# GpSimd adds the output bias in the first and last attention phase, and the last expert phase gets more buffers

## The chip, the core and the metric

The kernel runs on one core of a Trainium2 chip. The metric is the time of one execution on the device in microseconds (us). The core has five engines that run side by side and meet at semaphores: TensorE (PE; the loading of its weights is shown as PEld), VectorE (DVE), ScalarE (ACT), GpSimd (POOL) and SyncE (SP), which here issues most of the transfers. Each engine takes its instructions in the order in which they are written. PE writes to PSUM; GpSimd's work in this kernel is on SBUF only.

## What is computed

The input x holds 64 batches of 64 tokens with 128 features, 4096 tokens in all, in float32. Four pairs of layers follow each other; every layer is added to x:

```
x = x + L0_xattn(ctx, layernorm(x)) ;  x = x + L0_ffn(layernorm(x))
x = x + L1_xattn(layernorm(x), ctx) ;  x = x + L1_ffn(layernorm(x))
x = x + L2_xattn(layernorm(x), ctx) ;  x = x + L2_ffn(layernorm(x))
x = x + L3_xattn(layernorm(x), ctx) ;  x = x + L3_ffn(layernorm(x))

L0_xattn ends in   concat([tgt, tgt_update]) @ W_out.T + b_out
L3_xattn ends in   out @ w_proj.T + b_proj
L3_ffn:   expert = argmax(softmax(tokens @ Wr + br));  h = relu(x @ W1[expert] + b1[expert])
          y = (h @ W2[expert] + b2[expert]) * probability of the expert
```

The change touches the two biases b_out and b_proj, and the buffers of the experts' phases of L0 and L3 (the ones with one weight matrix in and one out, called plain here; L1 and L2 are gated and use other code).

## The kernel before

The 4096 tokens are 32 tiles of 128 tokens (TILES), four tiles are a group (GT). The eight layers are eight phases, one after the other, with names that the profile shows as prefixes: l0a (attention), l0f (experts), l1a, l1f, l2d, l2f, l3a, l3f. x stays in SBUF the whole time (shown as `carried`).

**Attention phases l0a and l3a.** A software pipeline over the tiles, written out by hand for each engine as a loop over j from -4 to 32 or 33. In step j PE turns the probabilities of tile j (`turn_p`), makes the scores of tile j+1, projects tile j+3, weighs the values of tile j and ends tile j-1 with `final`: the output's products into `y_ps`. DVE begins its step j with `update(j-2)`, which waits for `final`, adds `y_ps` to x (`add_to_x`, line 1282) and takes its statistics; then come `norm(j+5)` (x normed into xn, waits for POOL's `rstd`), `arrive` of a later tile, `soften(j+1)` (the minimum of the scores), the copies of the projections and `scale_o(j)`. POOL's step j is `rstd_out` of the tile that has just arrived (lines 544 and 547), in l3a two gathers of the answers of the layer before (line 516), then `step_pool(j-1)`: the scatters of rows to their expert's slots (line 251; two in each step of a stretch that follows the end of a unit of 8 tiles), and in each odd step `rows_out`, two tiles normed for the router (line 241). PE turns these rows inside `final`, ahead of its products (`window_pe`, line 262). So POOL's queue sets when PE can go on with that window.

The bias of the output is a product too: `core.top_row` is a matrix with a first row of ones, `b_o` and `b_proj` are matrices with the bias in their first row (lines 1494 and 2683).

**Experts' phases l0f and l3f** (`plain_experts_phase`). Each expert's tokens lie in slots in DRAM; 39 tiles of 128 slots are worked through, in 10 groups of four. Group s of slots is loaded by SP (`load_slots`, lines 161 and 162: a register load and a DMA for each tile) into `xs[s % SLOT_BUFS]`. PE turns group s+1 at the start of group s (`turn_slots`, line 1033), DVE copies it out (`xs_out`, line 1122), DVE copies the weights of tile i+3 to `w_here` (line 1127), PE projects tile i+3 (line 1044) and sums up tile i (lines 1060 and 1062), ACT does the function in between (line 1100). In l3f the rows in `xs` also hold x, the router's odds and the way back, so a buffer is in use until `answers(s)` on DVE (line 1172) has made the result from it; POOL then scatters the four tiles to the output, one indirect DMA each (line 1213). `answers(s-1)` stands in DVE's loop at the second tile of group s. SP's load of group s therefore waits in l3f for

```
if out is not None and s >= SLOT_BUFS:
    sp.wait_ge(done["answered"], at["answered"] + group_end(s - SLOT_BUFS))
```

with SLOT_BUFS = 3: for the answers of group s-3. In l0f, during 10 tiles from the ninth on, DVE has a further piece of work for a later phase in each tile (`plugs.piece`).

Of the kernel before, what the change touches and what calls it, by code (L numbers as in the profile page):

```python
# [135 lines left out]
SLOT_BUFS = 3  # L136
GATHER_BUFS = 4
# [831 lines left out]
PLAIN_HIDDEN = 4  # L969


def plain_experts_phase(core, cfg, io, loaded, out=None, lens=None):
# [8 lines left out]
    words = chunks * P  # L981
    done, at = core.expert_signals.done, core.expert_signals.at()
    stored = list(core.stored_before)
    slot_loads = list(core.slot_loads_before)
    route_steps = [0]

    with ExitStack() as local:  # L987
# [7 lines left out]
        odds = sb("odds", [P, SLOT_BUFS, GT, NE]) if out is not None else None  # L995
# [11 lines left out]
        w_here = sb("w_here", [P, PLAIN_HIDDEN, words])  # L1007
# [11 lines left out]
        def slots_there(s):  # L1019
            return slot_loads[s % SLOT_BUFS] + (s // SLOT_BUFS * GT + group_end(s) - s * GT) * 16  # L1020
# [4 lines left out]
        def _(pe):  # L1025
            mmul = nc.tensor.matmul

            def turn_slots(s):
                n = min(GT, tiles - s * GT)
                pe.wait_ge(core.slots_in[s % SLOT_BUFS], slots_there(s))  # L1030
                pe.wait_ge(done["xs_ready"], at["xs_ready"] + s - 1)
                for t in range(n):
                    mm = nc.tensor.transpose(x_ps[:, s % 2, t * P:(t + 1) * P], xs[:, s % SLOT_BUFS, t, normed],  # L1033
# [3 lines left out]
            def project(i):  # L1037
# [5 lines left out]
                for c in range(chunks):  # L1043
                    mm = mmul(h_ps[:, i % PLAIN_HIDDEN, c * P:(c + 1) * P],  # L1044
                              w_here[:, i % PLAIN_HIDDEN, c * P:(c + 1) * P],
# [32 lines left out]
        def _(act_eng):  # L1078
# [9 lines left out]
            def odds_of(s):  # L1088
                act_eng.wait_ge(done["gap_ready"], at["gap_ready"] + s + 1)
                to = odds[:, s % SLOT_BUFS, 0:group_end(s) - s * GT, :]  # L1090
# [24 lines left out]
        def _(dve):  # L1115
# [8 lines left out]
            def weights(i):  # L1124
                dve.wait_ge(done["projected"], at["projected"] + i - PLAIN_HIDDEN + 1)
                begin = nc.vector.value_load(core.owner_in[0:1, i:i + 1], min_val=0, max_val=(NE - 1) * words)  # L1126
                V.tensor_copy(w_here[:, i % PLAIN_HIDDEN, :], io["w_in"][:, bass.ds(begin, words)])\  # L1127
# [25 lines left out]
            def gaps(s):  # L1153
                dve.wait_ge(core.slots_in[s % SLOT_BUFS], slots_there(s))
                n, b = group_end(s) - s * GT, s % SLOT_BUFS
# [4 lines left out]
            def answers(s):  # L1160

                n, b = group_end(s) - s * GT, s % SLOT_BUFS
                if s >= 2:
                    dve.wait_ge(core.out_sent[s % 2], s // 2 * GT * 16)
# [18 lines left out]
            xs_out(0)  # L1183
            biases(link, GT, tiles)
# [21 lines left out]
        def _(pool):  # L1206
            if out is None:
                return
            for i in range(tiles):
# [5 lines left out]
                                             oob_is_err=False).then_inc(core.out_sent[s % 2], 16)  # L1215
# [1936 lines left out]
```

## Time and profile before

| what | us |
|---|---|
| median of 3 runs | 1686.64 (1682.18 to 1687.12) |
| the profiled execution, its own time | 1681.1 |
| its span in the trace | 1679.3 |
| PE busy | 1368.5 (81%) |
| DVE busy | 1071.5 (64%) |
| ACT busy | 762.0 (45%) |
| POOL busy | 633.8 (38%) |
| mean granted clock of TensorE, of full speed | 0.903 |

The shares are means over eight phases with different limits. The profile's slices show PE at 9 tenths or more in most slices, and at 2 to 7 tenths where a phase ends or begins and in the last phase. By the lines' first and last start, l0a ends at about 190 us, l0f runs from about 203 to 301, l3a from about 1265 to 1566 and l3f from about 1575 to the end.

### The profile page before, as it was taken

To read this page: it belongs to the slowest core of one execution; us is meant where nothing else is said; L and a number is where in the kernel's file an instruction comes from. 1 tells how busy PE (TensorE), PEld (TensorE's weight loads), DVE (VectorE), ACT (ScalarE), POOL (GpSimd) and SP (SyncE) were. 2 spreads that over 40 slices of the span, in tenths; PEclk is the share of its full clock that TensorE was granted. 3 is DMA by queue.
4 is the path that set the end of the run, shared out by engine and by line. 5 is a ranking of instruction groups with operands and counts; after the bars stand their busy time and mean duration, and the time that the engine had idled before them with its cause. 6 is when DMAs were issued, how large, how long until landed. Compare 5 with 4: busy or idle time off the path is not lost. (4 is left out here: it accounts for less than half of the span.)

```text
span 1679.3 us, 47977 instructions
## 1 busy us (share of the span) xinstructions
PE 1368.5 (81%) x16850; PEld 1144.5 (68%) x16850; DVE 1071.5 (64%) x3213; ACT 762.0 (45%) x2095; POOL 633.8 (38%) x861
## 2 busy tenths in 40 slices
PE   5999499699999999998599953534992999998465
PEld 4877389577777787776389733534991777777454
DVE  5888553366667667766467477753554899986433
ACT  3655155244444444443146425412441888886121
POOL 2455500413232442513500267572006456543344
PEclk9999699899999999999699975756996999998698
DMA  9940111344433400000123253111322211110231
GB/s 335 377 155 16 40 50 50 114 180 172 172 153 144 156 22 20 30 5 14 34 78 103 70 150 106 59 52 59 94 80 61 86 39 49 45 46 27 81 81 50
DMA packets 122329, 153.49 MB, mean 91 GB/s; under 512 B 24415, under 2 KB 106339, under 8 KB 116593
## 3 DMA queue, kind: packets, MB, share of 16 engines
q1 hardware_dynamic: 106480, 121.77, 21.7%
q0 software_dynamic: 13024, 27.46, 5.4%
q8 instruction: 142, 2.33, 0.6%
q10 hardware_dynamic: 2592, 1.20, 0.3%
q14 instruction: 91, 0.74, 0.1%
HBM read 68.28 MB, written 82.53 MB: 90 GB/s over the span
## 5 line engine op out<-in xcount | busy, mean ns | idle before, releaser
L251 POOL DMA_INDIRECT slots<-carried,dest x160 | 156.8, 980 | 62.3 <-issue 44.8
L1828 PEld LDWEIGHTS l1a_t_ps<-l1a_ctx,s_l1a_w_k 128*128 128x128 f32 x1024 | 118.4, 194 | 25.1 <-issue 25.1
L1828 PE MATMUL l1a_t_ps<-l1a_ctx,s_l1a_w_k 128*128 128x128 f32 x1024 | 124.3, 281 | 0.0
L1818 PE MATMUL l1a_vo_ps<-s_l1a_w_v,l1a_ctx 128*64 128x512 f32 x512 | 116.9, 599 | 0.0
L516 POOL DMA_INDIRECT l3a_y_back<-answers,back x64 | 64.2, 1003 | 135.6 <-DMA answers<-y_sb 119.5
L2727 ACT ACTIVATE l3a_probs<-l3a_s_ps,l3a_least 128x128 f32<-128x128 f32 x384 | 102.3, 406 | 2.0 <-DVE l3a_least L2801 1.9
L1927 ACT ACTIVATE l1a_kt<-l1a_t_ps,s_l1a_null_k 128x512 f32<-128x512 f32 x64 | 44.0, 687 | 129.3 <-PE l1a_t_ps L1828 129.3
L241 POOL TENSOR_SCALAR carried<-carried,mean_var,rstd 128x128 f32<-128x128 f32 x96 | 84.2, 884 | 5.2
L2619 PEld LDWEIGHTS l3a_t_ps<-ident,l3a_probs 128*128 128x128 f32 x512 | 60.6, 149 | 36.2 <-issue 21.0
L2720 ACT ACTIVATE l3a_pt<-l3a_t_ps 128x512 f32<-128x512 f32 x128 | 71.2, 607 | 27.2 <-PE l3a_t_ps L2619 26.5
L2801 DVE TENSOR_REDUCE l3a_least<-l3a_s_ps 128x8 f32<-128x1024 f32 x64 | 74.8, 1210 | 8.9 <-PE l3a_s_ps L2632 8.8
L2619 PE MATMUL l3a_t_ps<-ident,l3a_probs 128*128 128x128 f32 x512 | 74.2, 291 | 6.2 <-DVE l3a_v_all L2817 5.3
L681 PE MATMUL l2f_h_ps<-l2f_xs_t,l2f_w_here 128*128 128x128 f32 x568 | 76.8, 280 | 0.7 <-DVE l2f_w_here L818 0.7
L1818 PEld LDWEIGHTS l1a_vo_ps<-s_l1a_w_v,l1a_ctx 128*64 128x64 f32 x512 | 33.9, 137 | 60.0 <-issue 60.0
L681 PEld LDWEIGHTS l2f_h_ps<-l2f_xs_t,l2f_w_here 128*128 128x128 f32 x568 | 70.8, 197 | 1.1 <-ACT l2f_xs_t L746 1.1
L1969 POOL TENSOR_SCALAR l1a_y_var<-l1a_y_mv 128x1 f32<-128x1 f32 x32 | 7.3, 229 | 163.3 <-DVE l1a_y_mv L2043 163.2
L2041 DVE BATCH_NORM_STATS2 l1a_y_stats<-l1a_y_ps 128x6 f32<-128x128 f32 x32 | 9.5, 298 | 90.8 <-PE l1a_y_ps L1864 90.8
L1864 PE MATMUL l1a_y_ps<-s_l1a_w_o,l1a_ot 128*128 128x128 f32 x512 | 64.7, 280 | 3.2 <-DVE l1a_y_sb L2052 3.2
L2673 PE MATMUL l3a_o_ps<-l3a_v_all,l3a_pt 128*64 128x9 f32 x2048 | 66.4, 205 | 1.1 <-ACT l3a_pt L2720 1.1
L2673 PEld LDWEIGHTS l3a_o_ps<-l3a_v_all,l3a_pt 128*64 128x64 f32 x2048 | 63.5, 140 | 5.1 <-issue 1.6
L1100 ACT ACTIVATE l3f_hid_t<-l3f_h_ps,l3f_bias 128x128 f32<-128x128 f32 x78 | 24.4, 363 | 91.9 <-PE l3f_h_ps L1044 91.9
L921 POOL DMA_INDIRECT l1f_y_back<-answers,back x24 | 22.8, 951 | 113.9 <-DMA answers<-y_sb 106.9
(465 smaller groups left out, 3854.5 us busy)
## 6 DMA issues: line engine op xcount, KB each, us to landing
last_slots<-l1a_zeros SPq DMA_DIRECT2D x33, 1064.0 KB
slots<-l0a_zeros SPq DMA_DIRECT2D x8, 2112.0 KB, 13.6
xs<-slots SPq DMA_DIRECT2D x181, 64.0 KB
answers<-y_sb SPq DMA_DIRECT2D x43, 256.0 KB, 2.4
xs<-last_slots SPq DMA_DIRECT2D x39, 133.0 KB
l0a_ctx<-in_ctx_t SPq DMA_DIRECT2D x32, 128.0 KB, 7.0
l1a_ctx<-in_ctx_t SPq DMA_DIRECT2D x32, 128.0 KB
l2d_ctx<-in_ctx_tok SPq DMA_DIRECT2D x8, 512.0 KB, 5.5
```

The costliest lines, as they stand in the source:

```text
L241: ins = core.nc.gpsimd.tensor_scalar(self.rows[:, b, t, :], core.x[:, i, :], core.mean_var[:, i, 0:1], core.rstd[:, i:i + 1], ALU.subtract ...
L251: core.nc.gpsimd.indirect_dma_start(core.table[:, :], bass.IndirectOffsetOnAxis(ap=core.dest[:, k, i:i + 1], axis=0), self.sent_rows[:, i, ...
L516: core.nc.gpsimd.indirect_dma_start(self.y_back[:, i % Y_BUFS, k, :], None, core.answers[0:self.cfg.tiles * P, :], bass.IndirectOffsetOnAx ...
L681: mm = mmul(h_ps[:, bank, c * P:(c + 1) * P], w_here[:, r % HIDDEN, c * P:(c + 1) * P], xs_t[:, s % 2, t * P:(t + 1) * P], start=True, sto ...
L1818: mm = mmul(vo_ps[h * S:(h + 1) * S, b, :, :], ctx_sb[:, i % SLOTS, half, b * S:(b + 1) * S], io["w_v"][:, half, h * 512:(h + 1) * 512], s ...
L1828: mm = mmul(bank_of("keys", i, half)[:, c * P:(c + 1) * P], io["w_k"][:, part, col:col + P], ctx_sb[:, i % SLOTS, part, :], start=(part == ...
L1864: mm = mmul(y, ot[:, i % 2, h, m, :], io["w_o"][:, h * HALF + m, :], start=(h + m == 0), stop=(h * HALF + m == PAIRS1 - 1))
L2619: mm = nc.tensor.transpose(t_ps[:, r % 2, h * P:(h + 1) * P], probs[:, r * BANK_HEADS + h, :], core.ident[:, :])
L2673: mm = mmul(o_view[b * S:(b + 1) * S, h, :], pt[:, h, b * S:(b + 1) * S], v_all[:, j % SLOTS, b, h, :], start=True, stop=True)
L2720: A.activation(pt[:, heads_of(r), :], t_ps[:, r % 2, :], ACT.Copy).then_inc(done["pt_ready"], 1)
L2727: ins = A.activation(probs[:, n, :], s_ps[:, r, h, :], ACT.Exp, scale=-1.0, bias=least[:, n:n + 1])
L2801: V.tensor_reduce(least[:, 8 * n:8 * n + 8], s_ps[:, banks, :, :].rearrange("p r h k -> p (r h) k"), AX, ALU.min).then_inc(done["lowest"], 1)
```

## The change

1. In l0a and l3a the product of the bias is gone from PE's `final`. POOL adds the bias to x instead, in place, three tiles ahead (`add_bias`, step j adds to tile j+3, after `rstd_out` and the gathers and before the scatters and rows), once DVE has normed that tile. DVE's `update` waits for it (`biased`). The bias arrays hold the bias in all 128 partitions.
2. In l3f `xs` has 5 buffers for 3 (LAST_SLOT_BUFS); l0f keeps 3.
3. In l0f and l3f `w_here` has 6 buffers for 4 (PLAIN_WEIGHTS), and DVE copies weights 5 tiles ahead for 3; two of these copies now stand ahead of the long `biases` at the start.
4. Two semaphores (`last_cleared`, `out_sent`) are taken over by others that count the same kind of thing (`slots_cleared`, `gathered`).

```diff
+LAST_SLOT_BUFS = 5
+PLAIN_WEIGHTS = 6
...
             def weights(i):
-                dve.wait_ge(done["projected"], at["projected"] + i - PLAIN_HIDDEN + 1)
+                dve.wait_ge(done["projected"], at["projected"] + i - PLAIN_WEIGHTS + 1)
...
             xs_out(0)
+            for i in range(PLAIN_HIDDEN - 1, PLAIN_WEIGHTS - 1):
+                weights(i)
             biases(link, GT, tiles)
...
             for i in range(tiles):
-                if i + PLAIN_HIDDEN - 1 < tiles:
-                    weights(i + PLAIN_HIDDEN - 1)
+                if i + PLAIN_WEIGHTS - 1 < tiles:
+                    weights(i + PLAIN_WEIGHTS - 1)
...
             def load(s):
-                sp.wait_ge(done["xs_turned"], at["xs_turned"] + s - SLOT_BUFS + 1)
-                if out is not None and s >= SLOT_BUFS:
-                    sp.wait_ge(done["answered"], at["answered"] + group_end(s - SLOT_BUFS))
+                sp.wait_ge(done["xs_turned"], at["xs_turned"] + s - bufs + 1)
+                if out is not None and s >= bufs:
+                    sp.wait_ge(done["answered"], at["answered"] + group_end(s - bufs))
...
+def add_bias(core, pool, i, bias):
+
+    done, at = core.attention_signals.done, core.attention_signals.at()
+    pool.wait_ge(done["normed"], at["normed"] + i + 1)
+    core.nc.gpsimd.tensor_tensor(core.x[:, i, :], core.x[:, i, :], bias, ALU.add).then_inc(done["biased"], 1)
...
                 mmul(y_ps[:, 0:D], xt[:, i % XT_BUFS0, :], io["w_o"][:, 0, :], start=True, stop=False)
-                mmul(y_ps[:, 0:D], core.top_row[:, :], io["b_o"], start=False, stop=False)
                 mmul(y_ps[:, 0:D], ot[:, :], io["w_o"][:, 1, :], start=False, stop=True).then_inc(done["final"], 1)
...
+                if j == -3:
+                    for s, v in loaded:
+                        pool.wait_ge(s, v)
+                if tile(j + 3):
+                    add_bias(core, pool, j + 3, io["b_o"])
...
                 dve.wait_ge(done["final"], at["final"] + i + 1)
                 if i < dispatch.FIRST_LATE:
                     dispatch.window_dve(dve, i)
+                dve.wait_ge(done["biased"], at["biased"] + i + 1)
                 add_to_x(core, Link(dve, done["add_step"], at["add_step"] + i * ADD_STEPS), i, y_ps[:, 0:D], stats)
...
-                mmul(y_ps[:, 0:D], ot[:, :], io["w_proj"], start=True, stop=False)
-                mmul(y_ps[:, 0:D], core.top_row[:, :], io["b_proj"], start=False, stop=True).then_inc(done["final"], 1)
+                mmul(y_ps[:, 0:D], ot[:, :], io["w_proj"], start=True, stop=True)\
+                    .then_inc(done["final"], 1)
...
+                core.slot_bufs = LAST_SLOT_BUFS if cfg.times_prob else SLOT_BUFS
+                core.xs = both.enter_context(nc.sbuf_tensor(f"xs_{p}", [P, core.slot_bufs, GT, core.table.shape[1]], F32))
...
-    out["l0a_b_o"] = np.zeros((P, D), np.float32)
-    out["l0a_b_o"][0] = a["L0_xattn_b_out"]
+    out["l0a_b_o"] = everywhere(a["L0_xattn_b_out"])
```

How the instructions stand on POOL in l0a, in the stretch in which the first unit's rows are scattered. L251 are the scatters, L225 to L241 make the rows that PE turns. Before:

```order
L544 TENSOR_SCALAR l0a_arrival_var<-mean_var 128x1 [waits dispatch_arrived]
L547 TENSOR_TENSOR rstd<-l0a_arrival_var,minus_half 128x1 [waits dispatch_arrived_var]
L251 DMA slots<-carried,dest 33792x128 [waits dispatch_rows_ready,dispatch_placed] x2
L225 TENSOR_SCALAR l0a_route_var<-mean_var 128x2 [waits attention_updated]
L228 TENSOR_TENSOR rstd<-l0a_route_var,minus_half 128x2 [waits dispatch_row_var]
L241 TENSOR_SCALAR carried<-carried,mean_var,rstd 128x128 [waits scattered_7,dispatch_row_rstd]
```

The same place of the changed kernel (the lines of the code are one further down):

```order
L545 TENSOR_SCALAR l0a_arrival_var<-mean_var 128x1 [waits dispatch_arrived]
L548 TENSOR_TENSOR rstd<-l0a_arrival_var,minus_half 128x1 [waits dispatch_arrived_var]
L1287 TENSOR_TENSOR carried<-carried,s_l0a_b_o 128x128 [waits attention_normed]
L252 DMA slots<-carried,dest 33792x128 [waits dispatch_rows_ready,dispatch_placed] x2
L226 TENSOR_SCALAR l0a_route_var<-mean_var 128x2 [waits attention_updated]
L229 TENSOR_TENSOR rstd<-l0a_route_var,minus_half 128x2 [waits dispatch_row_var]
L242 TENSOR_SCALAR carried<-carried,mean_var,rstd 128x128 [waits scattered_7,dispatch_row_rstd]
```

L1287, the addition of the bias, stands ahead of the scatters and so ahead of the rows that PE waits for; there is one in each step.

SP's queue in l3f, where the last load of group 2 ends and the first of group 3 begins (a load is a register load of the row, two small register steps and the DMA). Before:

```order
L161 TENSOR_LOAD slot_rows
L161 ISA x2
L162 ISA
L162 DMA xs<-last_slots 128x266
L161 TENSOR_LOAD slot_rows [waits experts_answered,experts_xs_turned]
```

After:

```order
L162 TENSOR_LOAD slot_rows
L162 ISA x2
L163 ISA
L163 DMA xs<-last_slots 128x266
L162 TENSOR_LOAD slot_rows [waits experts_xs_turned]
```

The loads of groups 3 and 4 no longer wait for answers; the first that does is that of group 5, and it waits for the answers of group 0, as group 3 did before.

DVE's queue at the start of l3f, from the copy of group 0 on (L1122, after it L1125; L1127, after it L1130, copies a tile's weights; L1126 and L1129 are its register load). Before:

```order
L1122 COPY l3f_xs_t<-l3f_x_ps 128x512 [waits experts_projected,experts_xs_turned]
L1133 TENSOR_TENSOR l3f_past<-s_starts,ends 128x280
L1135 TENSOR_TENSOR l3f_owned<-l3f_past 128x35x6 [waits experts_route_step]
L1137 TENSOR_SCALAR l3f_owned<-l3f_past 128x35 [waits experts_route_step]
L1138 COPY l3f_owned<-l3f_past 128x35 [waits experts_route_step]
```

After:

```order
L1125 COPY l3f_xs_t<-l3f_x_ps 128x512 [waits experts_projected,experts_xs_turned]
L1129 TENSOR_LOAD owner_in [waits experts_projected]
L1129 ISA x2
L1130 ISA
L1130 COPY l3f_w_here<-w_in 128x256
L1129 TENSOR_LOAD owner_in [waits experts_projected]
L1129 ISA x2
L1130 ISA
L1130 COPY l3f_w_here<-w_in 128x256
L1136 TENSOR_TENSOR l3f_past<-s_starts,ends 128x280
L1138 TENSOR_TENSOR l3f_owned<-l3f_past 128x35x6 [waits experts_route_step]
```

Two copies of weights have moved ahead of the biases of the tiles from group 1 on, and with these ahead of what follows them, the copy of group 1 among it. l0f begins in the same way.

No transfer is moved past another in SP's queue; only the waits in front of them differ.

## Rows read from the trace of the kernel before

**Rows 1.** Windows: busy time of each engine, granted clock (PEclk), DMA share, GB/s

```profile
core 0: us, PE busy (x) PEld busy (x) DVE busy (x) ACT busy (x) POOL busy (x), PEclk, DMA share, GB/s
...
45.00:190.00 145.00, 130.11 (x2315) 110.11 (x2315) 116.12 (x460) 77.13 (x297) 83.87 (x133) 0.97 0.44 155
...
1310.00:1560.00 250.00, 233.59 (x3424) 185.43 (x3424) 213.79 (x572) 196.51 (x603) 127.08 (x179) 0.93 0.18 50
...
1577.00:1679.00 102.00, 65.15 (x425) 58.47 (x425) 36.80 (x135) 25.52 (x88) 38.55 (x39) 0.87 0.25 68
...
1588.53:1658.35 69.82, 47.23 (x310) 42.31 (x309) 24.66 (x91) 18.38 (x64) 27.75 (x28) 0.90 0.29 77
```

**Rows 2.** Waits in l3f: total us, times, longest

```profile
DVE l3f_xs_t L1122 <- PE l3f_x_ps L1033: 36.2, 9, 5.4
...
PE l3f_x_ps L1033 <- DMA xs<-last_slots: 15.5, 7, 2.9
...
PE l3f_h_ps L1044 <- DVE l3f_w_here L1127: 6.9, 8, 1.1
```

**Rows 3.** Timeline in l3f, one round of a load: start, duration, engine

```profile
1621.47 1.13 DVE L1172 SCALAR_TENSOR_TENSOR y_sb<-l3f_y_ps,l3f_share,xs 128x128 f32<-128x128 f32 x4
...
1623.39 3.63 SPq L162 DMA_DIRECT2D xs<-last_slots  x4
...
1629.11 0.66 PE L1033 MATMUL l3f_x_ps<-ident,xs 128*128 128x128 f32 x4 [2.19 <-DMA xs<-last_slots]
```

**Rows 4.** Timeline in l3f: turns of groups 2 and 9, a wait for weights

```profile
1588.53 0.60 PE L1033 MATMUL l3f_x_ps<-ident,xs 128*128 128x128 f32 x4
...
1593.11 0.68 PE L1044 MATMUL l3f_h_ps<-l3f_xs_t,l3f_w_here 128*128 128x128 f32 x4 [1.07 <-DVE l3f_w_here L1127]
...
1658.35 0.55 PE L1033 MATMUL l3f_x_ps<-ident,xs 128*128 128x128 f32 x3 [1.01 <-DMA xs<-last_slots]
```

**Rows 5.** Lines in l3f: busy us, mean ns, idle before

```profile
L1213 POOL DMA_INDIRECT out<-y_sb,l3f_to_row x39 | 38.6, 989 | 70.6 <-DVE y_sb L1172 61.8 <-issue 8.5 <-DVE l3f_to_row L1165 0.3
...
L1127 DVE COPY l3f_w_here<-w_in 128x256 f32 x39 | 12.6, 322 | 15.9 <-issue 6.8 <-DVE y_sb L1172 6.0 <-PE l3f_h_ps L1044 3.0
```

**Rows 6.** Timeline in l3f: answers of groups 0 and 7, last scatter

```profile
1590.61 1.13 DVE L1172 SCALAR_TENSOR_TENSOR y_sb<-l3f_y_ps,l3f_share,xs 128x128 f32<-128x128 f32 x4
...
1660.38 1.13 DVE L1172 SCALAR_TENSOR_TENSOR y_sb<-l3f_y_ps,l3f_share,xs 128x128 f32<-128x128 f32 x4
...
1674.85 0.98 POOL L1213 DMA_INDIRECT out<-y_sb,l3f_to_row  x1 [0.30 <-issue]
```

**Rows 7.** Waits in l0f

```profile
PE l0f_h_ps L1044 <- DVE l0f_w_here L1127: 4.9, 7, 1.3
```

**Rows 8.** Timeline of PE in l0a: the bias product and the next

```profile
67.84 0.39 PE L1494 MATMUL l0a_y_ps<-s_l0a_b_o,top_row 128*128 128x128 f32 x2
68.06 0.39 PE L1495 MATMUL l0a_y_ps<-s_l0a_w_o,l0a_ot 128*128 128x128 f32 x2
```

**Rows 9.** Tile l3a_y_ps: idle until this instruction (us, times)

```profile
  PE l3a_y_ps L2683: 6.7, 18
```

**Rows 10.** Waits in l0a

```profile
PE l0a_y_ps L262 <- POOL carried L241: 3.1, 4, 0.8
PEld l0a_t_ps L1428 <- ACT l0a_probs L1544: 2.8, 11, 0.3
```

**Rows 11.** Timeline in l0a, POOL and PE: start and end of the burst

```profile
100.06 0.24 POOL L544 TENSOR_SCALAR l0a_arrival_var<-mean_var 128x1 f32<-128x1 f32 x1 [1.66 <-DVE mean_var L538]
...
114.44 1.60 POOL L241 TENSOR_SCALAR carried<-carried,mean_var,rstd 128x128 f32<-128x128 f32 x2
...
116.29 0.41 PE L262 MATMUL l0a_y_ps<-ident,carried 128*128 128x128 f32 x2 [0.77 <-POOL carried L241]
```

**Rows 12.** Lines of POOL over the whole span

```profile
L241 POOL TENSOR_SCALAR carried<-carried,mean_var,rstd 128x128 f32<-128x128 f32 x96 | 84.2, 884 | 5.2
...
L544 POOL TENSOR_SCALAR l0a_arrival_var<-mean_var 128x1 f32<-128x1 f32 x32 | 7.3, 229 | 70.6 <-DVE mean_var L538 70.5
```

**Rows 13.** Timeline of DVE while l3a fills

```profile
1295.12 0.35 DVE L2794 TENSOR_SCALAR l3a_xn<-carried,mean_var,rstd 128x128 f32<-128x128 f32 x1 [0.60 <-POOL rstd L547]
```

More of the change, by code:

```diff
@@ L994, in plain_experts_phase @@
         hits = sb("hits", [P, TILES, NE])
-        odds = sb("odds", [P, SLOT_BUFS, GT, NE]) if out is not None else None
+        odds = sb("odds", [P, bufs, GT, NE]) if out is not None else None
         odds_sum = sb("odds_sum", [P, GT]) if out is not None else None
@@ L1006, in plain_experts_phase @@
         xs_t = sb("xs_t", [P, 2, GN])
-        w_here = sb("w_here", [P, PLAIN_HIDDEN, words])
+        w_here = sb("w_here", [P, PLAIN_WEIGHTS, words])
         hid_t = sb("hid_t", [P, PLAIN_HIDDEN, words])
@@ L1219, in load @@
             def load(s):
-                sp.wait_ge(done["xs_turned"], at["xs_turned"] + s - SLOT_BUFS + 1)
-                if out is not None and s >= SLOT_BUFS:
-                    sp.wait_ge(done["answered"], at["answered"] + group_end(s - SLOT_BUFS))
+                sp.wait_ge(done["xs_turned"], at["xs_turned"] + s - bufs + 1)
+                if out is not None and s >= bufs:
+                    sp.wait_ge(done["answered"], at["answered"] + group_end(s - bufs))
                 for k in range(s * GT, min((s + 1) * GT, tiles)):
                     load_slots(core, sp, k)
-            for s in range(1, min(SLOT_BUFS, groups)):
+            for s in range(1, min(bufs, groups)):
                 load(s)
@@ L1230, in _ @@
             for s in range(groups):
-                if s + SLOT_BUFS < groups:
-                    load(s + SLOT_BUFS)
+                if s + bufs < groups:
+                    load(s + bufs)
                 if out is not None:
@@ L1243, in _ @@
             for b in range(2):
-                sp.wait_ge(core.out_sent[b], sum(16 for i in range(tiles) if i // GT % 2 == b))
+                sp.wait_ge(core.gathered[b], sent[b] + sum(16 for i in range(tiles) if i // GT % 2 == b))
     if plugs:
@@ L1251, in plain_experts_phase @@
     for s in range(groups):
-        core.slot_loads_before[s % SLOT_BUFS] += min(GT, tiles - s * GT) * 16
+        core.slot_loads_before[s % bufs] += min(GT, tiles - s * GT) * 16
     core.expert_signals.phase_ends({
@@ L1292 @@
             "cleared", "soft_step", "o_step", "add_step", "k_ready", "y_stats", "y_step"),
-    "Pool": ("pool_var", "y_rstd"),
+    "Pool": ("pool_var", "y_rstd", "biased"),
 }
@@ L1780, in _ @@
                         clear_last(k)
-            sp.wait_ge(core.last_cleared, LAST_CLEAR * 16)
+            sp.wait_ge(core.slots_cleared, (NE + LAST_CLEAR) * 16)
         @block.tensor
@@ L2781, in _ @@
                     arrivals.gather(pool, j + AHEAD3 + Y_BUFS)
+                if j == -3:
+                    for s, v in loaded:
+                        pool.wait_ge(s, v)
+                if tile(j + 3):
+                    add_bias(core, pool, j + 3, io["b_proj"])
                 if tile(j - 1):
@@ L2841, in update @@
                     dispatch.window_dve(dve, i)
+                dve.wait_ge(done["biased"], at["biased"] + i + 1)
                 add_to_x(core, Link(dve, done["add_step"], at["add_step"] + i * ADD_STEPS), i, y_ps[:, 0:D], stats)
@@ L2917, in program @@
         core.stored_before = [0, 0]
-        core.slots_in = [ctx.enter_context(nc.semaphore(f"slots_in_{b}")) for b in range(SLOT_BUFS)]
-        core.slot_loads_before = [0] * SLOT_BUFS
+        core.slots_in = [ctx.enter_context(nc.semaphore(f"slots_in_{b}")) for b in range(LAST_SLOT_BUFS)]
+        core.slot_loads_before = [0] * LAST_SLOT_BUFS
         core.gathered = [ctx.enter_context(nc.semaphore(f"gathered_{b}")) for b in range(Y_BUFS)]
@@ L2924, in program @@
         core.last_slots = nc.dram_tensor("last_slots", (NE * REGION, CARRIED), F32).ap()
-        core.last_cleared = ctx.enter_context(nc.semaphore("last_cleared"))
-        core.out_sent = [ctx.enter_context(nc.semaphore(f"out_sent_{b}")) for b in range(2)]
         io = {}
```

39 lines of the change are left out of this document (19 added, 20 removed).

## The prediction

> **What bounds the kernel now.** I read the busy time by windows first, phase by phase, then the waits inside the four phases that the change touches, then their timelines. In l0a and l3a PE is busy for 130.11 of 145 us and 233.59 of 250 us [rows 1], so both phases run at PE's pace with DVE close behind (116.12 and 213.79). In l3f it is another matter: PE is busy for 65.15 of 102 us, POOL for 38.55, DVE for 36.80. No engine fills that phase; something goes round in a circle. The waits name it: PE waits seven times, 15.5 us in all, for the loads of `xs`, and DVE waits 36.2 us for PE to turn what was loaded [rows 2]. The timeline shows one round [rows 3]: the answers of one group end at 1622.60, SP then issues four loads in 3.63 us, the last lands, and PE turns at 1629.11, 6.5 us after the answers. The next answers stand in DVE's queue behind the copy of what was just turned, so each group of four tiles needs one such round trip in its period. From the turn of group 2 to that of group 9 there are 69.82 us [rows 1, 4], 9.97 us for each of seven groups. The reader should see that this is the time of a circle (answers, issue, landing, turn, copy, answers) and no engine's own.
>
> **The change part by part.**
>
> *Five buffers for xs, in l3f.* The load of group s now waits for the answers of group s-5, not s-3: two periods earlier. Groups 1 to 4 are asked for at the start; four issues take 3.63 us plus the wait and register load in front of the first, about 4.5 us for a group, less than a period, so SP keeps up and a load lands two periods ahead of its turn. The wait of 15.5 us goes. What is late next? Seven groups have 47.23 us of PE's busy time at a mean clock of 0.90 [rows 1]; at full clock that is about 47.23 x 0.90 / 7 = 6.1 us for a group. POOL needs four scatters of 0.989 us with 0.30 us between them [rows 5, 6], 5.16 us. DVE has 24.66 / 7 = 3.5 us of busy time, and its gaps of register loads beside. So PE is next, at 6.1 us, and POOL just behind. I take 6.1: seven groups save 7 x (9.97 - 6.1) = 27 us. The bounds: only the 15.5 us of waits for loads go (the period stays 7.8 us because waits in sequence take their place), or the groups come at POOL's 5.16 us, which saves 69.82 - 36.1 = 33.7 us. The tail is unchanged: from the answers of group 7 at 1660.38 POOL has eleven scatters back to back to 1675.83 and the last has to land [rows 6]; that stays behind group 7's answers whatever the period. Counted from the front, answers of group 0 at 1590.61 plus 39 scatters of 1.29 us is 1641, so POOL's own chain allows an end no earlier than about 1645, in line with the larger bound.
>
> *Six buffers for w_here.* In l3f PE waited 6.9 us for weights [rows 2], such as 1.07 us when DVE was busy with four answers [rows 4]. With copies five tiles ahead this is covered by two more tiles of PE's work; it is needed for the 6.1 us above and not counted again. In l0f the same wait is 4.9 us in seven places [rows 7], from the tiles with the extra piece of DVE's work. Two more tiles in advance cover about that much, but the first 0.7 us lies at the start, where the new order delays something else: two copies, each 0.32 us [rows 5] plus a register load of about as much, now stand ahead of the biases and of the second `xs_out`. So l0f gains 4.2 us (bounds 0 and 4.9), and in l3f the start loses 0.6 us (bounds 0 and 1.4).
>
> *The bias product.* From one product's start to the next there are 0.22 us [rows 8]: 32 tiles in two phases, 7.1 us each at most. In l0a PE already waits in 11 tiles for the exponentials of the next tile [rows 10], a chain that doesn't pass through `final`, so part of the gain becomes a longer wait there; I take 0.15 us for 26 tiles, -3.9 us. In l3a the two engines are nearly even: DVE waits 6.7 us in 18 places for `final` [rows 9], and no more than that can reach it; beyond it DVE itself binds. I take -4 us (bounds 0 and -6.7).
>
> *The addition on POOL.* No row shows this operation. The nearest is POOL's other pass over 128x128, 0.80 us (two in 1.60) [rows 11], 0.884 in the mean; below, the 128x1 operation at 0.229 us shows the fixed part [rows 12]. I take 0.8. Cover: in most steps POOL idles for more than that, waiting for the next tile to arrive, and the addition hides there. The cover is gone where scatters stand in the queue. In l0a POOL works without a pause from 100.06 to 116.04, three steps, and at the end of it PE waits 0.77 us for its rows [rows 11]; there are four such waits [rows 10], two in each of two bursts. Behind the scatters and rows stand three additions by then, so each burst ends 3 x 0.8 = 2.4 us later and PE with it: +4.8 us for two. Queued behind PE's wait there is the whole rest of the tile. The third burst comes when the additions are over. In l3a POOL has gathers as well, but its period is longer (250 us for some 32 tiles against 145 [rows 1]), and PE has no such wait there in the trace; I count nothing for its bursts. While l3a fills, POOL is the pace: DVE waits for `rstd` at 1295.12 [rows 13], and one addition now stands ahead of that one: +0.8 us; later ones find DVE busy.
>
> The Trainium skill has a price for the addition ("GPSIMD Engine Reference", section 3, Performance versus the Vector engine: two inputs share one read port, some 2.6 cycles for an element at 1.2 GHz). By it, an estimate, 128 elements are 0.28 us on top of a fixed part, about 0.5 us together; the sum would then be 2 us better. No row here shows it.
>
> *The added wait of DVE* (`biased`): the addition for tile i is issued two of DVE's steps before it is wanted. POOL lags by less than one step even at the end of a burst, so it costs nothing; if POOL lagged by two steps, everything in `update` and behind it would stop.
>
> **The sum.** -27 + 0.6 (l3f) - 4.2 (l0f) - 4 + 0.8 (l3a) - 3.9 + 4.8 (l0a) = -33 us. Against the profiled execution's own 1681.1 us that is 1648. That execution lies 5.5 us under the median of the three runs shown and near the lowest; I add half of it: 1651 us.
>
> **The rivals.**
> - *Only the waits for loads go.* Something else in sequence holds l3f at 7.8 us a group: DVE's register loads in front of each copy (6.8 us of idle in 39 copies [rows 5]) and its pauses after the answers. For it speaks that PE never ran at 6.1 us here for long. Against it, nothing in the circle is left but queues with spare time. Gain 15.5 + 6 us: 1662.
> - *POOL is the pace of l3f*, 5.16 us: gain about 40 in all, 1644.
> - *No change.* The load would wait for something else than the answers, such as the transfers' own speed. Rows 3 speak against it: issue comes right behind the answers. 1684.
> - *Slower: the addition is dear.* POOL's steps in l0a are 83.87 us busy in 145 [rows 1], and with the 0.3 us around its DMAs it has about 1 us to spare in a tile of 4.6 us (145 us for some 31 tiles). An addition above 1 us makes POOL the pace of l0a, above some 1.3 us that of l3a's gathering half. The gain of 33 + 5 us elsewhere is used up when 32 x (B - 1.0) + 20 x (B - 1.3) reaches 38, at B = 1.9 us; at 2.2 us the kernel takes about 1700 us. B would be 2.4 times the nearest row. The skill's page names a mechanism that points this way (section 1, Specifications: GpSimd's way into SBUF is shared with DVE where DVE reads two inputs from SBUF or runs in a 2-port mode); no row here shows DVE slowed by an addition on POOL.
>
> **How the numbers follow.** Forecast (l3f at 5.5 to 7 us a group) 0.74, POOL's pace 0.08, only the waits 0.11, no change 0.03, slower 0.04. A measurement of this kernel tells a change from none at about 0.3%, 5 us. The first three are faster: 0.93. The range holds them all from POOL's pace with a cheaper addition (1640) to the waits alone (1664), and leaves out about one in ten.
>
> **What would show it.** Right: the turns of groups 3 to 9 come 5.5 to 6.5 us apart with no wait for `last_slots`; POOL's scatters nearly touch; the granted clock in l3f rises to about 1. In l0f PE's wait for `w_here` is near zero. L1494 and L2683 are gone, the new POOL operation takes 0.5 to 0.9 us, and in l0a two waits of PE for POOL's rows grow to 2 us and more. Wrong: a wait for `biased` on DVE, a turn that still waits for a DMA, or an addition over 1 us.

## The result, and the profile after

The changed kernel takes 1645.61 us in the median of 4 runs (1640.4 to 1648.24), the kernel before beside it 1686.88 (1682.18 to 1689.21): ratio 0.9755, 95% interval 0.9723 to 0.9787. The forecast was 1651 with a range of 1640 to 1664. The profiled execution took 1646.36 us, its span is 1644.6, 34.7 us less than before. The medians lie 41.3 us apart, and in a later session, `after_again` below, 32.7; so the size of the gain is known to some 4 us either way. One execution of `w6_only` below, 1778.61 us at a granted clock of 0.78, was in a slower state of the device and is left out of its median.

Phase by phase, from the first and last starts of the same instructions in both traces:

| stretch | before | after | difference |
|---|---|---|---|
| l0a, sixth turn of POOL's rows to the fifteenth | 84.2 | 89.4 | +5.2 |
| l0f, first projection to last bias product | 92.3 | 90.1 | -2.2 |
| end of l0f to end of l2f | 962.1 | 965.3 | +3.2 |
| end of l2f to l3a's first product with `w_proj` | 53.9 | 54.1 | +0.2 |
| l3a, first to last product with `w_proj` | 232.9 | 227.8 | -5.1 |
| l3f, first turn to last scatter | 99.8 | 67.6 | -32.2 |

The +3.2 us in code that the change doesn't touch is chance: the same stretch took 961.8 to 964.0 us in the twelve traces of the experiments, and 961.8 in the one that is the changed kernel again (`after_again`). l0a begins when its first loads have landed, 44.4 to 50.4 us into the trace at its first turn of rows, and is compared from the sixth turn on for that reason.

l3f after, against the last two windows of [rows 1]. Windows of the whole phase, and of the stretch from the turn of group 2 to the last one:

```profile
core 0: us, PE busy (x) PEld busy (x) DVE busy (x) ACT busy (x) POOL busy (x), PEclk, DMA share, GB/s
...
1575.00:1646.00 71.00, 54.56 (x425) 52.24 (x425) 36.58 (x134) 25.53 (x88) 38.34 (x39) 0.86 0.36 97
...
1586.00:1624.00 38.00, 37.79 (x318) 36.45 (x317) 24.34 (x90) 18.67 (x65) 25.35 (x26) 1.00 0.47 129
```

The timeline of PE there, two turns of slots, and of POOL behind them:

```profile
1586.20 0.60 PE L1036 MATMUL l3f_x_ps<-ident,xs 128*128 128x128 f32 x4
1591.42 0.60 PE L1036 MATMUL l3f_x_ps<-ident,xs 128*128 128x128 f32 x4
...
1592.11 0.98 POOL L1218 DMA_INDIRECT out<-y_sb,l3f_to_row  x1 [0.30 <-issue]
1593.39 0.98 POOL L1218 DMA_INDIRECT out<-y_sb,l3f_to_row  x1 [0.30 <-issue]
1594.82 0.98 POOL L1218 DMA_INDIRECT out<-y_sb,l3f_to_row  x1 [0.44 <-DVE y_sb L1175]
```

PE is busy in 37.79 of 38 us at full clock. The turns come 5.22 to 5.58 us apart, where they came 9.97 apart on average [rows 4]; from the turn of group 2 to that of group 9 it is 37.24 us for 69.82, 5.32 for a group in the mean. POOL pauses for 0.30 us between scatters and once a group for 0.44 (0.63 and 0.96 in two groups): it loses 0.14 us to DVE in most groups. That it waits for DVE there can be read from a distance that stays the same: the first scatter of groups 1 to 7 starts 0.85 us after the end of DVE's first answer, in the changed kernel and before the change alike, where POOL had been idle for 3 to 6 us. Two groups of the changed kernel:

```profile
1604.37 1.13 DVE L1175 SCALAR_TENSOR_TENSOR y_sb<-l3f_y_ps,l3f_share,xs 128x128 f32<-128x128 f32 x4
1605.57 0.98 POOL L1218 DMA_INDIRECT out<-y_sb,l3f_to_row  x1 [0.44 <-DVE y_sb L1175]
...
1609.65 1.13 DVE L1175 SCALAR_TENSOR_TENSOR y_sb<-l3f_y_ps,l3f_share,xs 128x128 f32<-128x128 f32 x4
1610.86 0.98 POOL L1218 DMA_INDIRECT out<-y_sb,l3f_to_row  x1 [0.44 <-DVE y_sb L1175]
```

The waits of [rows 2] for loads and for weights are gone; what PE still waits for is the first copy of `xs_t`, and one wait of DVE is new, for scatters that free `y_sb`, near the end, where POOL's queue binds anyway:

```profile
PE l3f_h_ps L1047 <- DVE l3f_xs_t L1125: 3.5, 1, 3.5
...
DVE l3f_to_row L1168 <- DMA out<-y_sb,l3f_to_row: 4.2, 2, 3.2
```

l0a after: the new operation (count, then duration in ns as least/median/largest), and PE's waits (total, times, longest), against [rows 10]:

```profile
L1287 POOL TENSOR_TENSOR carried<-carried,s_l0a_b_o x32: 408/430/458, 15.2 to 160.2; 128x128 f32<-128x128 f32 x32
L1287 POOL TENSOR_TENSOR carried<-carried,s_l3a_b_proj x32: 409/434/485, 1296.4 to 1511.7; 128x128 f32<-128x128 f32 x32
...
PE l0a_y_ps L263 <- POOL carried L242: 6.8, 4, 2.1
```

Windows of 2 us around the second of these four waits (PE's turn at 113.79, after 1.98 us of waiting):

```profile
109.00:111.00 2.00, 1.94 (x50) 1.57 (x52) 1.87 (x8) 1.45 (x5) 1.66 (x3) 1.00 0.14 41
111.00:113.00 2.00, 0.81 (x30) 0.69 (x24) 1.51 (x6) 1.42 (x7) 1.81 (x4) 1.00 0.10 33
113.00:115.00 2.00, 1.21 (x10) 1.08 (x10) 0.54 (x2) 0.00 (x0) 1.68 (x4) 1.00 0.00 0
115.00:117.00 2.00, 2.00 (x38) 1.66 (x38) 1.90 (x9) 0.91 (x3) 0.31 (x2) 0.56 0.03 8
117.00:119.00 2.00, 2.00 (x33) 1.78 (x31) 0.21 (x2) 1.86 (x10) 1.82 (x4) 0.59 0.00 0
119.00:121.00 2.00, 2.00 (x40) 1.79 (x44) 1.92 (x8) 0.11 (x1) 1.59 (x2) 1.00 0.00 0
```

The reader should see two things one behind the other. PE stands idle for POOL's rows (0.81 us busy of 2, then 1.21), and just after it the granted clock is 0.56 and 0.59, so mostly at its lower level of 1.2 GHz, in the next 4 us. In the kernel before no window of 8 us from 40 to 176 us is below 1.00; after the change the ones at 112 and 152 are at 0.79.

### The profile page after: what moved, and what is told of

The parts are those of the page before. It is cut to its first block and busy times, and to the rows that moved or that the text cites. A ratio compares the mean times of both kernels' runs of the same rounds, so it can differ in the third digit from the quotient of the medians.

```text
span 1644.6 us, 47794 instructions
## 1 busy us (share of the span) xinstructions
PE 1347.1 (82%) x16722; PEld 1127.7 (69%) x16722; DVE 1069.3 (65%) x3213; ACT 761.4 (46%) x2095; POOL 659.9 (40%) x925
## 5 line engine op out<-in xcount | busy, mean ns | idle before, releaser
L1881 PEld LDWEIGHTS l1a_y_ps<-s_l1a_w_o,l1a_ot 128*128 128x128 f32 x512 | 60.9, 195 | 3.6 <-DVE l1a_y_sb L2069 3.4
```

The lines of the kernel that those rows point to most:

```text
L1881: mm = mmul(y, ot[:, i % 2, h, m, :], io["w_o"][:, h * HALF + m, :], start=(h + m == 0), stop=(h * HALF + m == PAIRS1 - 1))
```

## The experiments

Twelve kernels were run, one of them the changed kernel again. Each is compared with the kernel before on the same chip in the same session; what isn't named is as in the changed kernel. The kernel before took 1682.31 us (23 runs) beside the first four, 1682.04 (9) beside the second four and 1678.4 (9) beside the last four.

**One part at a time.** `xs5_only`, the buffers of `xs` alone, with the bias as a product in l0a and l3a and no `add_bias`:

```diff
-PLAIN_WEIGHTS = 6
+PLAIN_WEIGHTS = 4
```

> Only part 2 of the change: xs has 5 buffers in l3f; w_here keeps 4 buffers and the bias stays a product in l0a and l3a. Theory A (the loads' round trip was the period, PE is next at about 5.3 us a group, the period seen in the changed kernel from 1586 to 1624): seven groups save 7 x (9.97 - 5.5) = 31 us, with DVE's weight copies only three tiles ahead still costing PE about 0.2 us a group, so 1656 (1653 to 1660), and no wait of PE for last_slots. Rival (both kinds of buffers are needed; with w_here at 4 PE waits for weights in most tiles): a period of 6.5 to 7.8 us, 1664 to 1671, with a wait for w_here in l3f above 10 us.

1663.85 us, ratio 0.9900 (0.9876 to 0.9923). The rival holds: the turns are 7.21 to 7.37 us apart (7.28 in the middle), not 5.5. No wait for `last_slots` is left. PE's wait for weights is 7.0 us in seven places, 1.0 a group, yet a group takes 2.0 us more than in the changed kernel. Its timeline shows why, one such place:

```profile
1606.42 0.68 PE L1047 MATMUL l3f_h_ps<-l3f_xs_t,l3f_w_here 128*128 128x128 f32 x4
...
1607.77 0.39 PE L1065 MATMUL l3f_y_ps<-s_l3f_b_out,top_row 128*128 x2
...
1608.57 0.43 DVE L1130 COPY l3f_w_here<-w_in 128x256 f32 x1 [0.74 <-DVE y_sb L1175]
1609.14 0.68 PE L1047 MATMUL l3f_h_ps<-l3f_xs_t,l3f_w_here 128*128 128x128 f32 x4 [0.98 <-DVE l3f_w_here L1130]
...
1609.86 0.62 ACT L1103 ACTIVATE l3f_hid_t<-l3f_h_ps,l3f_bias 128x128 f32<-128x128 f32 x2 [2.09 <-PE l3f_h_ps L1047]
1609.91 0.71 PE L1063 MATMUL l3f_y_ps<-w_out,l3f_hid_t 128*128 x4
...
1610.67 0.61 PE L1047 MATMUL l3f_h_ps<-l3f_xs_t,l3f_w_here 128*128 128x128 f32 x4
```

DVE's copy is late because it stands behind the four answers. The projections of three tiles in a row are 2.72 and 1.53 us apart, where the changed kernel has 1.12 to 1.37 within most groups. Only 0.98 us of this is shown as idle: a product ahead of a gap is counted with the whole time until its result is out (0.28 us, where the next one in a row adds 0.11), and so is each of those that follow the late one in series, PE to ACT and back.

`w6_only`, the buffers of `w_here` alone, the bias a product again:

```diff
-LAST_SLOT_BUFS = 5
+LAST_SLOT_BUFS = 3
```

> Only part 3: w_here has 6 buffers in l0f and l3f; xs keeps 3 in both, the bias stays a product. Theory A: l0f gets 3 us shorter, l3f nothing, since its period is the loads' round trip whatever the weights do: 1683 to 1684, with PE's waits for last_slots in l3f at 15.5 us or more. Rival (the weights' wait was part of the circle in l3f): the 6.9 us go there too, 1677.

1677.49 us, ratio 0.9976 (0.9960 to 0.9992). l0f is 2.5 us shorter (89.8 for 92.3). In l3f the first turn and the last are 83.3 us apart, as before (83.3); the 6.9 us of waits for weights are gone, and the waits for loads have grown from 15.5 to 25.2 us:

```profile
PE l3f_x_ps L1036 <- DMA xs<-last_slots: 25.2, 7, 4.4
```

So the weights alone give l3f next to nothing (0.4 us from first turn to last scatter) and `xs` alone 19.1 us of the 32.2: the rest needs both.

`bias_only`, the addition alone:

```diff
-LAST_SLOT_BUFS = 5
-PLAIN_WEIGHTS = 6
+LAST_SLOT_BUFS = 3
+PLAIN_WEIGHTS = 4
```

> Only part 1: GpSimd adds the bias in l0a and l3a; xs has 3 buffers, w_here 4. Theory A: l3a 5 us shorter, l0a the same within 1 us (some 6 us of products gone, 3.9 us more of waits for POOL's rows, and two stretches of 3 to 4 us at 1.2 GHz behind the two longest of them, 1.7 us each): 1681 to 1682, with a granted clock of about 0.79 in the 8 us that follow the second wait of each burst. Rival (the drop of the clock and the 2.8 us by which l2d came later in the changed kernel belong to that one execution, or to the buffers): no drop here, and l0a 4 us shorter, 1677.

1680.8 us, ratio 0.9998 (0.9982 to 1.0014): nothing that can be measured. l3a is 3.9 us shorter (229.0 for 232.9), l0a from the sixth turn on 2.3 us longer (86.5 for 84.2). The drop of the clock is there (0.80 from 144 to 152, inside the second burst), so it doesn't come from the buffers.

**Where the addition stands.** `bias_late`:

```diff
-                if tile(j + 3):
-                    add_bias(core, pool, j + 3, io["b_o"])
...
                 if tile(j - 1):
                     dispatch.step_pool(pool, j - 1, updated, 2)
+                if tile(j + 3):
+                    add_bias(core, pool, j + 3, io["b_o"])
```

> The changed kernel, but in POOL's step the addition of the bias stands behind the scatters and the rows, not ahead of them, in both phases. Theory A (what the first phase loses comes from additions queued ahead of the rows that PE turns, and from the clock that falls behind the long waits): PE's four waits for POOL's rows in l0a go back from 6.8 us to 3 to 4 us in all, the granted clock stays at 1.00 until l0a's end, l0a is 5 to 7 us shorter than in the changed kernel: 1639 (1637 to 1642). Rival B (additions on POOL slow DVE's and POOL's other work, wherever they stand in the queue): no change against the changed kernel, 1645. Rival C: the addition comes too late now, DVE waits for `biased`, 1650 or more.

1646.44 us, ratio 0.9792 (0.9765 to 0.9819): no gain that the time shows, and PE's four waits still are 6.0 us. That spoke for rival B, but the bursts themselves got shorter (19.8 and 20.3 us for 20.7, in the table below), so the place in the queue does matter. Within a burst POOL never catches up, so the additions of the steps before stay ahead of the rows even so. `defer` takes ten of them out of the bursts:

```diff
+LATE_BIAS = {17: (17, 18), 18: (19, 20, 21), 25: (25, 26), 26: (27, 28, 29)}
...
-                if tile(j + 3):
+                if tile(j + 3) and not DEFERRED_FROM(j + 3):
                     add_bias(core, pool, j + 3, io["b_o"])
...
                     dispatch.step_pool(pool, j - 1, updated, 2)
+                for i in LATE_BIAS.get(j, ()):
+                    add_bias(core, pool, i, io["b_o"])
```

> The changed kernel, with l0a's additions of the steps in which POOL scatters (tiles 17 to 21 and 25 to 29) moved behind the last rows that PE waits for: two after the rows of step 17, three after step 18, the same at 25 and 26. Moving each addition behind its own step's rows (bias_late) had left those of the earlier steps ahead, and PE's waits at 6.0 us. Theory A (additions queued ahead of the rows delay PE, and the clock falls behind its longest waits): PE's waits for POOL's rows in l0a come back to 3 to 3.5 us in all, no window of l0a below a clock of 1.00 before the end, and the stretch of the output's products in l0a, 142.7 us in the kernel before and 145.4 in the changed one, comes to 137 to 140; the time 1639 to 1641. Rival B (the additions slow DVE or POOL's arrivals wherever they stand): 144 to 146 us, 1645.

1643.44 us, ratio 0.9779 (0.9753 to 0.9806). The waits are 4.7 us, not 3 to 3.5, and the output's products still span 143.4 us, not 137 to 140; but from 64 to 176 us no window is at a lower clock (the one from 56 to 64 is, at 0.79), and the table below shows the bursts as short as with the product:

```profile
112.00:120.00 8.00, 6.75 (x127) 5.97 (x128) 6.87 (x27) 5.15 (x21) 6.95 (x11) 1.00 0.15 39
152.00:160.00 8.00, 6.78 (x142) 5.97 (x149) 5.91 (x22) 4.58 (x20) 7.18 (x13) 1.00 0.09 28
```

`l3_bias` leaves l0a as it was:

```diff
                 mmul(y_ps[:, 0:D], xt[:, i % XT_BUFS0, :], io["w_o"][:, 0, :], start=True, stop=False)
+                mmul(y_ps[:, 0:D], core.top_row[:, :], io["b_o"], start=False, stop=False)
...
-                if tile(j + 3):
-                    add_bias(core, pool, j + 3, io["b_o"])
```

> The changed kernel with the bias of l0a as a product again; l3a keeps GpSimd's addition and both kinds of buffers stay. Theory A: l0a's stretch goes back from 145.4 to 142.5 us with a clock of 1.00 and PE's waits for POOL's rows at 3.1 us, everything else stays: 1643 (1641 to 1644). Rival B (the stretch differs from one execution to the next by as much): 1645.6, the same as the changed kernel.

1642.5 us, ratio 0.9771 (0.9749 to 0.9793).

**How dear.** `twice` puts a second addition, of zeros into a tile that nobody reads, ahead of each of l0a's:

```diff
+                    nc.gpsimd.tensor_tensor(spare[:, j % 4, :], zeros[:, 0:D], zeros[:, D:2 * D], ALU.add)
                     add_bias(core, pool, j + 3, io["b_o"])
```

> The changed kernel with a second addition on GpSimd in each of l0a's 32 steps, of zeros into a tile that nobody reads, ahead of the one that counts; so GpSimd's price there is 0.86 us and its queue some 1.0 us longer a step, the price of the prediction's term. Theory A (price times the additions ahead of each burst's rows): PE's waits for POOL's rows in l0a grow from 6 to 7 us to 11 to 14 us, the clock falls behind each, 5 to 8 us more than the changed kernel, 1652. Rival (POOL has enough idle time, only its order in a step matters): 1646 to 1648.

1647.41 us, ratio 0.9813 (0.9783 to 0.9843): the time is the rival's. The added additions take 456 ns each. The waits are 6.7 us in all, no more than in the changed kernel, so the expectation on them missed. The distance between turns is what grew. In us, from one turn of PE's rows to another; the turns are counted from 0 here, so that 5-14 is the sixth to the fifteenth, and the bursts are 5-7 and 9-11:

| kernel | 5-7 | 7-9 | 9-11 | 11-12 | 12-14 | 5-14 |
|---|---|---|---|---|---|---|
| before, `xs5_only`, `w6_only` | 19.5 | 19.3 to 19.4 | 19.5 to 19.6 | 9.3 | 16.5 | 84.2 to 84.3 |
| `l3_bias`, `l3_bias_again` | 19.5 | 19.3 to 19.4 | 19.5 to 19.6 | 9.3 | 16.9 to 17.1 | 84.7 to 84.8 |
| `bias_only` | 20.7 | 19.3 | 20.8 | 9.0 | 16.8 | 86.5 |
| `xs4` | 20.7 | 19.3 | 20.7 | 9.0 | 16.4 | 86.1 |
| `no_b_out` (below) | 20.2 | 19.3 | 20.7 | 9.0 | 17.0 | 86.1 |
| `w5` | 20.7 | 20.7 | 20.9 | 9.0 | 16.8 | 87.9 |
| the changed kernel, `after_again` | 20.7 | 20.7 | 20.7 to 20.9 | 10.3 to 10.4 | 16.8 | 89.3 to 89.4 |
| `bias_late` | 19.8 | 19.5 | 20.3 | 10.3 | 16.4 | 86.3 |
| `twice` | 21.5 | 19.3 | 22.2 | 9.0 | 16.4 | 88.4 |
| `defer` | 19.5 | 19.3 | 19.5 | 8.9 | 16.8 | 84.0 |

One addition in each step makes a burst 1.2 us longer (0.7 once, in `no_b_out`), two 2.0 to 2.7, none inside it nothing. The fall of the clock costs another 1.4 us where it comes behind the burst (7-9: 20.7 for 19.3; 11-12: 10.4 for 9.0). Where it comes inside, it adds next to nothing: of the two bursts of `bias_only` only the second has it, and they take 20.7 and 20.8 us. In `twice` it falls inside the bursts, while PE would have to wait for POOL anyway:

```profile
104.00:112.00 8.00, 6.60 (x92) 5.80 (x93) 4.99 (x19) 3.17 (x13) 7.15 (x13) 0.79 0.50 159
144.00:152.00 8.00, 5.75 (x98) 4.89 (x93) 4.22 (x16) 3.10 (x14) 7.14 (x13) 0.79 0.08 27
```

So the price is read from the distance of turns; a wait's own size mixes POOL's lateness with PE's slower pace.

**How many buffers.** `xs4` has LAST_SLOT_BUFS = 4, `w5` has PLAIN_WEIGHTS = 5.

> The changed kernel with 4 buffers for xs in l3f, not 5. Theory A (answers, issue, landing, turn, copy and answers make a circle of 9.97 us in the kernel before; with one more buffer it spans two groups, 5.0 us for each, just under PE's 5.24): 1646, within 1 us of the changed kernel, with a few short waits for last_slots. Rival (the four issues of a group take SP 4.5 us and the landing varies, so that the fourth buffer leaves nothing to spare): 6 to 6.5 us a group, 1651 to 1655.

1645.25 us, ratio 0.9784 (0.9764 to 0.9805), turns 5.22 to 5.72 us apart, no wait for `last_slots`: the fifth buffer buys nothing.

> The changed kernel with 5 buffers for w_here, not 6. With 4 the turns came 7.28 us apart, with 6 they come 5.24 apart, though PE's wait for the weights was counted as 1.0 us a group only. Theory A (the wait is one stall a group behind the four answers on DVE; a buffer covers one tile of PE, 1.12 us, of a real loss of 2.0): 6.1 us a group, 1652 (1650 to 1654). Rival C (one buffer covers the 1.0 us that is shown): 5.3 us, 1646.

1650.13 us, ratio 0.9812 (0.9787 to 0.9837), turns 6.05 to 6.23 us apart. PE's wait is 0.3 us at each place and the loss 0.8 us a group:

```profile
PE l3f_h_ps L1047 <- DVE l3f_w_here L1130: 1.6, 6, 0.3
```

**What binds l3f now.** `no_b_out` leaves the bias of the last output out of l3f:

```diff
-                mmul(to, core.top_row[:, :], io["b_out"][:, bass.ds(begin, D)], start=False, stop=True)\
-                    .then_inc(done["summed"], 1)
+                if out is None:
+                    mm = mmul(to, core.top_row[:, :], io["b_out"][:, bass.ds(begin, D)], start=False, stop=True)
+                mm.then_inc(done["summed"], 1)
```

> The changed kernel, with the products of the bias b_out left out in l3f alone, so that its answers lack that bias: PE has 36 products for a group of four tiles in place of 44, about 4.3 us in place of 5.24. POOL's four scatters stay at 5.16 us a group. Theory A (PE is the pace of l3f now, POOL 0.08 us behind it): the turns come 5.15 to 5.2 us apart in the middle, the scatters touch, the time is 1644 to 1645. Rival (PE alone is the pace): 4.4 us a group, 1638.

1644.54 us, ratio 0.9795 (0.9765 to 0.9825). The turn of group 3 comes 4.76 us after that of group 2; from there on they are 5.20 to 5.36 us apart: with 36 products for 44, the pace is no faster. PE alone is not the pace, and POOL alone isn't either, since it still pauses once a group for DVE's answers:

```profile
1603.45 0.98 POOL L1219 DMA_INDIRECT out<-y_sb,l3f_to_row  x1 [0.30 <-issue]
1604.87 0.98 POOL L1219 DMA_INDIRECT out<-y_sb,l3f_to_row  x1 [0.44 <-DVE y_sb L1176]
```

PE now waits for the copies of `xs_t` (1.5 us in 6 places), so DVE's queue of register loads, weight copies and answers stands there at about 5.3 us a group as well. DVE's first answers of a group come 5.29 us apart in it from group 2 to 5, and as far apart in `l3_bias`, which has the 44 products. And though PE is shown busy in 37.79 of 38 us in the changed kernel, its 44 products, at 0.11 us each in a row, fill 4.9 us of a group only. That DVE sets the pace is read from waits and distances; no run shortens its queue.

**The changed kernel against the best variant**, side by side, no edit in `after_again`, that of `l3_bias` in the other:

> The changed kernel itself once more, on the chip of the three kernels beside it, since the runs so far compare it with its variants over different chips only through the kernel before: 1645, ratio to the kernel before 0.976 to 0.979. In l0a, from PE's sixth turn of rows to its ninth 29.6 to 31.1 us, from the ninth to the fifteenth 56.4 to 58.4.

1645.74 us (1644.99 to 1648.29), ratio 0.9797 (0.9772 to 0.9822).

> The kernel with the bias of l0a as a product, that of l3a on GpSimd, and both kinds of buffers, again, beside the changed kernel. Theory A (in l0a the additions cost 1 to 2 us at each burst, and take away 0.1 us a tile or less elsewhere): 28.9 us from the sixth turn to the ninth and 55.5 from the ninth to the fifteenth, 2 to 4 us faster than the changed kernel in the same session. Rival (the difference is chance between executions): within 1 us of it.

1642.32 us (1638.92 to 1643.8), ratio 0.9769 (0.9743 to 0.9795). Each of its five runs is faster than each of the five of the changed kernel, 3.4 us between the medians, though the two intervals against the kernel before overlap. The distance of turns from the sixth to the fifteenth says the same by itself, in one trace of each: 84.8 us for 89.3. In these two traces l0f differs too, by 1.6 us (88.5 for 90.1), through a fall of the clock that other kernels with the addition don't have.

## Why the prediction was right, step by step

- **Five buffers for `xs`, -27 us.** Right in mechanism and near in size: -32.6 us from the turn of group 2 to that of group 9, inside the bounds of -15.5 and -33.7. But 5.32 us a group is just under the 5.5 to 7 that the forecast stood for and the 5.5 to 6.5 that were to show it right. The term that was off is PE's "6.1 us for a group". It took PE's busy time of before, 47.23 us for some 310 products, and scaled it by the clock. But a product that stands alone is counted with 0.28 us and one in a row adds 0.11: four in a row take 0.60 us, as the turns in [rows 4] show. `xs5_only` has 41.87 us for 311 products at a clock of 1.00, the changed kernel 37.79 for 318. Counted in a row, 44 products are 4.9 us, and the measured pace is 5.24 at its best. The Trainium skill says at the head of "Perfetto Trace Analysis" that the busy time of matmuls is a bad metric for how close a kernel is to its roofline, because matmuls are pipelined. These rows agree: the busy time of nearly the same products was 47.23 (at a mean clock of 0.90), 41.87 and 37.79 us. I had not used it.
- **The rival "POOL is the pace" (5.16 us).** Its time, 1644, is nearer than the forecast's, but not its reason: POOL still waits for DVE once a group in both the changed kernel and `no_b_out`. By the distances PE (5.22 to 5.24 at best), DVE (5.29) and POOL (5.16) stand within 0.2 us of each other.
- **Six buffers for `w_here`, needed for that pace.** Right: with 4 it is 7.28 us, with 5 6.06, with 6 5.24 in the middle. The prediction counted the 6.9 us of waits as what they hide; they hide twice that.
- **"Only the waits for loads go", 7.8 us a group.** This is what `xs5_only` does (7.28 us, 1663.85): the rival was real for `xs` alone, and the weights' buffers are what excluded it.
- **l0f, -4.2 us.** The size was right where the clock stayed up. In seven of the eleven traces with the weights' buffers (`defer`, `bias_late`, `l3_bias` and its repeat, `xs4`, `w5`, `twice`) l0f takes 88.2 to 88.5 us, 3.8 to 4.2 less; in the other four, the changed kernel both times among them, 89.8 to 90.5. PE waits for weights no longer, but it now waits for `l0f_xs_t` twice in the stretch in which DVE has the further piece of work, which the prediction didn't have; the wait at the start is 2.7 us as before. In the four slower traces the clock falls behind the second of these waits, and the turn of slots after it comes 12.3 to 12.4 us after the last, for 10.1 to 10.9 in the seven: some 1.6 us. PE's two waits in the changed kernel from 240 to 256 us, then the stretch just behind the second wait in the changed kernel and in `l3_bias`, which has a wait of the same 1.8 us:

```profile
PE l0f_h_ps L1047 <- DVE l0f_xs_t L1125: 3.0, 2, 1.8
...
255.00:259.00 4.00, 4.00 (x22) 3.95 (x21) 2.08 (x7) 1.15 (x5) 0.00 (x0) 0.57 0.25 66
...
253.00:257.00 4.00, 4.00 (x37) 3.92 (x36) 2.31 (x7) 2.29 (x8) 0.00 (x0) 1.00 0.22 58
```

- **l3f's start, +0.6 us:** first turn to first scatter 17.0 us for 16.8, and 16.0 to 17.1 in the other traces with six or five buffers for the weights, so no loss can be told. **l3a's fill, +0.8:** +0.2, as the addition is shorter.
- **l3a's product, -4 us:** -3.5 to -5.2 in all traces with the addition, bounded by DVE as said (without it the stretch took 232.9, 233.5 and once 236.4 us); DVE's wait for `final` went from 6.7 us in 18 places [rows 9] to 3.0 in 8.
- **l0a's product, -3.9 us: wrong.** Outside the bursts, where the clock stays up (7-9, 11-12 and 12-14 of the table, ten tiles), `defer`, `bias_only` and `twice` take 44.7 to 45.1 us for 45.2 before: 0.05 us a tile at most, not 0.15. The product's 0.22 us is mostly not on the path there. Why 11-12 gives 0.3 us and 12-14 takes it back is open.
- **The bursts, +4.8 us:** 2.3 us in `bias_only`, and 5.2 us in the changed kernel, near the forecast by luck, for it is by another sum than mine. The additions are half as dear as I took them (0.43 us for 0.8, and under the 0.5 to 0.9 that were to show the prediction right), and give 1.2 us a burst for the forecast 2.4; the clock's fall behind a long wait, which no term had, gives 1.4 more where it isn't covered. The Trainium skill's price ("GPSIMD Engine Reference", section 3), 0.5 us by estimate, was nearer than my row.
- **Slower, if the addition is dear:** the price stayed far below 1.9 us. The mechanism that the same page names in section 1, a way into SBUF shared with DVE where DVE reads two inputs from SBUF or runs in a 2-port mode, could not show in DVE's `add_to_x` (277 ns for 278), which reads one of its inputs from PSUM. DVE is slowed in the norm, which goes from SBUF to SBUF and has a median of 0.33 us: two of the four norms in `bias_late`'s l0a that run at the same time as an addition take 0.64 and 0.51 us (the other two 0.33). Whether it is by that mechanism, no run here shows. POOL's other work does the same, as a norm of 0.56 us beside a gather in l3a in the kernel before and in the changed one. In the changed kernel's l0a no norm met an addition, so this is not what l0a lost; what it costs elsewhere is a few tenths of a microsecond. No wait for `biased` appears in any trace. One such pair of `bias_late`:

```profile
46.11 0.64 DVE L1606 TENSOR_SCALAR l0a_xn<-carried,mean_var,rstd 128x128 f32<-128x128 f32 x1 [0.28 <-issue]
46.22 0.45 POOL L1287 TENSOR_TENSOR carried<-carried,s_l0a_b_o 128x128 f32<-128x128 f32 x1
```

The sum hit in part by luck: l3f gave 5.8 us more than forecast, while l0a and l0f together gave 6.3 less, 4.4 of it by three falls of the clock (two in l0a, one in l0f) that no term had.

## What to carry to other kernels

When a round trip is removed, price the next limit by counting instructions at their distance in a row, not by busy time from a stretch with gaps: a wait that the profile shows as 1.0 us cost 2.0 of the period here, because what follows it runs in series. Two shortages in one loop (slots and weights) must go together; alone they gave 19.1 and 0.4 of 32.2 us. Work moved to an engine with idle time is free only where its queue has the idle time: ask for its bursts, and for who waits at their end; and give a phase back what doesn't pay there, as the product in l0a, for 3.4 us.

## What was not expected of the hardware

A wait of PE of 1.98 us, 10 us after one of 0.98, was followed by 4 us at a mean granted clock of 0.58 (1.2 GHz for most of it), and cost 1.4 us beyond itself. In the five traces with the product in l0a, where the waits for POOL's rows are 0.8 to 0.9 us, no such fall came from 40 to 176 us; with the addition it came behind or in some bursts and not in others (in `xs4` from 104 to 120 at 0.90 and 0.88), which is why this phase differs by up to 3 us between traces of nearly the same code. A long wait alone doesn't bring it: in l0f a wait of 1.8 us was followed by a fall in four traces and by none in six. Before the sixth turn, which the comparison leaves out, there are falls too, from 48 to 80 us, in five of the nine traces with the addition and in none with the product; PE has waits of 1.4 to 2.8 us there whose end the profile doesn't explain, and no run looked for their cause.
